# Two mixture-of-experts layers: the first token tiles through every expert, the rest routed

### What is the reference?

```python
def _L1_ffn_ref(x, w_router, w_up, b_up, w_down, b_down):      # 8 experts, hidden width 512
    logits = jnp.einsum('bsd,ed->bse', x, w_router)
    top_logits, idx = jax.lax.top_k(logits, K)                  # K = 2
    router_weights = jax.nn.softmax(top_logits, axis=-1)
    h = jax.nn.gelu(jnp.einsum('eud,bsd->bseu', w_up, x) + b_up[None, None], approximate=False)
    y = jnp.einsum('edu,bseu->bsed', w_down, h) + b_down[None, None]
    y_k = jnp.take_along_axis(y, idx[..., None], axis=2)
    return jnp.einsum('bskd,bsk->bsd', y_k, router_weights)

def _L3_ffn_ref(x, gate_w, expert_gate, expert_up, expert_down, shared_gate, shared_up, shared_down):  # width 352
    shared = _ffn(xf, shared_gate, shared_up, shared_down)      # silu(x gate) * (x up), then down
    probs = jax.nn.softmax(xf @ gate_w.T, axis=-1)
    topw, topi = jax.lax.top_k(probs, TOP_K)                    # TOP_K = 2
    topw = topw / (topw.sum(-1, keepdims=True) + 1e-20)
    ...                                                         # sum over experts of weight * _ffn(xf, expert)
    return (shared + routed).reshape(B, S, H)

x = x + _layernorm(_L1_ffn_ref(_layernorm(x), ...))             # and the same for layer 3
```

### What does the change do?

The first 4 token tiles of layer 1 and the first 2 of layer 3 (`DENSE`) go through all eight experts directly from the transposed tokens, and the result is summed with a weight per token and expert (`comb`, zero for experts not chosen). Only the other tiles are routed: 31 slot tiles in layer 1, 35 in layer 3; 24 and 28 scatters of rows. The dense items run one after the other on all engines, after the shared expert's four items in layer 3, and before the first slot tile. The logits' matmuls stand in the normalisation ahead, batch by batch behind the transposes. The two best experts are found by two rounds of maximum, comparison and first match instead of by comparing all pairs of experts. In layer 1 the down bias, which was one more matmul in each slot tile, becomes weights (transposed) times biases, once for all tokens. The results are read back by two queues, and summed batch by batch in the normalisation that follows.

```diff
-SLOT_TILES = B * S * TOP // P + E - 1
+DENSE = {1: 4, 3: 2}
+SLOT_TILES = {k: (T - n) * TOP + E - 1 for k, n in DENSE.items()}
-CHUNKS = (0, 3, 15, 27, SLOT_TILES)
+CHUNKS = {k: (0, 3, 11, 21, n) for k, n in SLOT_TILES.items()}
 # norm_stage, VectorE and TensorE
                 if post and n < B:
+                    if net.gather:
+                        net.gather(ve, n)
                     stats(0, n)
...
                     last.then_inc(xt_ready.sem, 1)
+                    if logits and g:
+                        pe.wait_ge(turned_act.sem, turned_act.at(g))
+                        logits(pe, g - 1)
+                if logits:
+                    pe.wait_ge(turned_dve.sem, turned_dve.at(1))
+                    logits(pe, B - 1)
 # SparseWeights
+    def logits(self, pe, g):
+        if g == 0:
+            pe.wait_ge(self.w_in.sem, self.w_in.at(16 * self.router_loads))
+        for t in range(g * TB, (g + 1) * TB):
+            last = pe.matmul(self.route_ps[:, 0, t * E:(t + 1) * E], self.net.xnT[:, t * P:(t + 1) * P], self.router[:, :], start=True, stop=True)
 # sparse_stage
+    shared = [(E, g * S, S) for g in range(B)] if gated else []
+    items = shared + [(e, 0, DT * P) for e in range(E)]
 # GpSimd
-            for t in range(T):
+            for t in range(DT, T):
                 for j in range(TOP):
                     po.indirect_dma_start(slots[:, :], ..., rows[:, j, t, :], None).then_inc(dispatched.sem, 16)
 # TensorE
+            def dense_hidden_of(s):
+                e, o, n_tok = items[s]
+                for n, m in enumerate(sizes):
+                    if s:
+                        pe.wait_ge(dense_hidden.sem, dense_hidden.at((s - 1) * NU + n + 1))
+                    for j in range(1 + int(gated)):
+                        c = j * hidden + n * P
+                        last = pe.matmul(dense_bank(n, j)[0:m, 0:n_tok], w.up[:, e, c:c + m], net.xnT[:, o:o + n_tok], start=True, stop=True)
+                    last.then_inc(dense_up.sem, 1)
+            def dense_result(s):
+                e, o, n_tok = items[s]
+                pe.wait_ge(dense_hidden.sem, dense_hidden.at((s + 1) * NU))
+                if s:
+                    pe.wait_ge(dense_added.sem, dense_added.at(s))
+                for t in range(n_tok // P):
+                    for n, m in enumerate(sizes):
+                        last = pe.matmul(ddown_ps[:, t * C:(t + 1) * C], d_hid[0:m, s % 2, n, t * P:(t + 1) * P], w.down[0:m, e, n, :], ...)
+                last.then_inc(dense_down.sem, 1)
...
-                if not gated:
-                    last = pe.matmul(down_ps(i), w.const[0:1, ...ones...], w.b_down[0:1, e, :], start=False, stop=True)
-            pe.wait_ge(w_in.sem, w_in.at(16 * w.router_loads))
-            for t in range(T):
-                last = pe.matmul(route_ps[:, t * E:(t + 1) * E], net.xnT[:, t * P:(t + 1) * P], w.router[:, :], start=True, stop=True)
...
+            dense_hidden_of(0)                       # ahead of the counts and ranks
...
+            for s in range(len(items)):
+                if s + 1 < len(items):
+                    dense_hidden_of(s + 1)
+                dense_result(s)
+                if not gated and s == 2:
+                    turn_comb()                      # 16 matmuls: weights by token turned to weights by expert
+                if not gated and s in (3, 4):
+                    bias_of(2 * (s - 3))             # 4 matmuls each
+                    bias_of(2 * (s - 3) + 1)
+            pe.wait_ge(dense_added.sem, dense_added.at(len(items)))
...
             turn(0)
 # VectorE: choose
+            def first_largest(values, j):
+                link(ve.tensor_reduce(red[:, j, :], values, AX_X, ALU.max))
+                link(ve.tensor_tensor(same[:, :, :], values, wide(red[:, j, :]), ALU.is_equal))
+                link(ve.tensor_tensor(same[:, :, :], same[:, :, :], first_of, ALU.mult))
+                link(ve.tensor_reduce(red[:, 4, :], same[:, :, :], AX_X, ALU.max))
+                return ve.tensor_tensor(chosen[:, j, :, :], same[:, :, :], wide(red[:, 4, :]), ALU.is_equal)
...
-            for g in range(B):
-                if g % 2 == 0:
-                    ve.wait_ge(results_in[g // 2].sem, results_in[g // 2].at(16 * TOP * 2))
-                ...                                  # sums of all batches, before the stage ends
+    def gather(ve, g):                               # called in the next norm_stage
+        if g not in sparse_batches:
+            return
+        ve.wait_ge(results_in[g].sem, results_in[g].at(16 * TOP))
+        a, b = max(g * TB, DT), (g + 1) * TB
+        for j in range(TOP):
+            net.dve.link(ve, ve.tensor_tensor(net.y[:, a:b, :], net.y[:, a:b, :], rows[:, j, a:b, 0:C], ALU.add))
```

More of the change, by code:

```diff
@@ L86, in __init__ @@
         self.spare = []
+        self.rows = self.sb(ctx, "pair_rows", [P, TOP, T, ROW], F32)
+        self.gather = None
     def sb(self, ctx, name, shape, dt=F32):
@@ L209, in _ @@
                 ve.wait_ge(xt_ready.sem, xt_ready.at(B))
-                ve.tensor_copy(*columns(B - 1))
+                ve.tensor_copy(*columns(B - 1)).then_inc(turned_dve.sem, 1)
         @block.scalar
@@ L236, in _ @@
                     ac.wait_ge(xt_ready.sem, xt_ready.at(n - 4))
-                    ac.copy(*columns(n - 5))
+                    ac.copy(*columns(n - 5)).then_inc(turned_act.sem, 1)
             if line:
@@ L283, in norm_stage @@
     normed_rest.close(B if pre else 0)
+    net.retire({"turned_act": B - 1 if pre else 0, "turned_dve": int(pre)})
+    if post:
+        net.gather = None
 class QkvWeights:
@@ L1387, in sparse_stage @@
     w_in, shared_in, expert_in, dispatched = w.w_in, w.shared_in, w.expert_in, net.sig("moe_dispatched")
-    slots_in = [net.sig(f"moe_slots_in{c}") for c in range(len(CHUNKS) - 1)]
+    slots_in = [net.sig(f"moe_slots_in{c}") for c in range(len(cuts) - 1)]
     returned = [net.sig(f"moe_returned{u}") for u in range(3)]
-    results_in = [net.sig(f"moe_results_in{u}") for u in range(2)]
+    results_in = [net.sig(f"moe_results_in{u}") for u in range(B)]
     slots_filled = net.sig("slots_filled")
+    rows = net.rows
@@ L1392, in sparse_stage @@
+    shared = [(E, g * S, S) for g in range(B)] if gated else []
+    items = shared + [(e, 0, DT * P) for e in range(E)]
+    sparse_batches = [g for g in range(B) if (g + 1) * TB > DT]
     with ExitStack() as ctx:
[L1393 to L1396, removed]
+        lg, ex, pr, rest, same = (net.sb(ctx, f"{n}{k}", [P, T, E]) for n in ("logits", "exp_logits", "prob", "unchosen", "same_value"))
+        red = net.sb(ctx, f"router_sums{k}", [P, 5, T])
@@ L1429, in _, with load_results, wait_returned @@
+        def load_results(q, j):
+            for g in sparse_batches:
+                a = max(g * TB, DT)
+                b = (g + 1) * TB
+                o = j * B * S
+                q.dma_start(rows[:, j, a:b, 0:C], pairs[o + a * P:o + b * P, :].rearrange("(t p) c -> p t c", p=P)).then_inc(results_in[g].sem, 16)
+        def wait_returned(q):
+            for u in range(3):
+                q.wait_ge(returned[u].sem, returned[u].at(16 * len(range(u, ST, 3))))
         @block.sync
         def _(sp):
-            slots = d[f"slots{k}"]
@@ L1432, in _ @@
-            sp.wait_ge(dispatched.sem, dispatched.at(16 * TOP * T))
-            for c, (a, b) in enumerate(zip(CHUNKS, CHUNKS[1:])):
+            sp.wait_ge(dispatched.sem, dispatched.at(16 * TOP * (T - DT)))
+            for c, (a, b) in enumerate(zip(cuts, cuts[1:])):
                 sp.dma_start(xs[:, a:b, :], slots[a * P:b * P, :].rearrange("(n p) r -> p n r", p=P)).then_inc(slots_in[c].sem, 16)
-            for u in range(3):
-                sp.wait_ge(returned[u].sem, returned[u].at(16 * (SLOT_TILES // 3)))
@@ L1437, in _ @@
-            pairs = d[f"pairs{k}"]
-            for g in range(B):
[L1439 to L1442, removed]
+            wait_returned(sp)
+            load_results(sp, 0)
         @block.gpsimd
         def _(po):
-            pairs, slots = d[f"pairs{k}"], d[f"slots{k}"]
+            po.memset(mask[:, 0:DT, :], 0.0)
@@ L1456, in _ @@
                                           rows[:, j, t, :], None).then_inc(dispatched.sem, 16)
-            for i in range(SLOT_TILES):
-                if i in CHUNKS:
-                    po.wait_ge(tokens_made.sem, tokens_made.at(chunk_of(i) + 1))
+            for i in range(ST):
+                if i in cuts:
+                    po.wait_ge(tokens_made.sem, tokens_made.at(chunk_of(k, i) + 1))
                 po.wait_ge(scaled.sem, scaled.at(i + 1))
@@ L1465, in _ @@
         def _(pe):
-            def shared_hidden_of(g):
+            def dense_hidden_of(s):
+                e, o, n_tok = items[s]
                 for n, m in enumerate(sizes):
[L1468 to L1473, removed]
@@ new lines, in dense_hidden_of @@
+                    last.then_inc(dense_up.sem, 1)
[6 more added lines that the diff above has]
```

(161 more changed lines are left out.)

186 lines of the change are left out of this document (95 added, 91 removed).

### Where does the old version spend its time?

How to read it: one execution, slowest core, us unless ns; L and a number is a source line. 1 busy time by engine, 2 the same in 40 slices (tenths; PEclk the granted TensorE clock), 3 DMA queues, 4 the chain that set the end, 5 groups by cost and what they waited for, 6 DMA issues and landing times. The chain is left out here.

```text
span 1713.9 us, 48547 instructions
## 1 busy us (share of the span) xinstructions
PE 1248.7 (73%) x19442; PEld 757.8 (44%) x19442; DVE 1064.0 (62%) x3426; ACT 765.4 (45%) x1346; POOL 407.2 (24%) x629
## 2 busy tenths in 40 slices
PE   4699999655999994099356999967677956166882
PEld 2144445330444453088321444445366842145882
DVE  5588884466888856033476888851754673752664
ACT  3166666351656665044331666673653533241222
POOL 3211110132111101733352111110240010525332
PEclk9599999565999995599775999988886977668996
DMA  3322220313222202130223222105203000023002
GB/s 105 105 77 78 79 76 9 125 59 115 77 82 82 77 12 106 50 82 29 84 69 108 80 85 86 60 19 25 109 1 53 0 3 0 31 104 100 26 26 85
DMA packets 83865, 110.38 MB, mean 64 GB/s; under 512 B 29291, under 2 KB 65691, under 8 KB 82562
## 3 DMA queue, kind: packets, MB, share of 16 engines
q1 hardware_dynamic: 64877, 65.13, 12.5%
q0 software_dynamic: 18256, 41.86, 9.1%
q10 hardware_dynamic: 549, 0.89, 0.2%
HBM read 84.05 MB, written 26.03 MB: 64 GB/s over the span
## 5 line engine op out<-in xcount | busy, mean ns | idle before, releaser
L825 DVE CUSTOM_DVE_ANT_0 biased_scores<-scores_ps,bias_strip 128x512 f32<-128x512 f32 x768 | 498.4, 688 | 130.5 <-PE scores_ps L707 105.8
L798 ACT ACTIVATE probs_t<-scores_t_ps 128x1024 f32<-128x1024 f32 x384 | 392.5, 1023 | 172.6 <-PE scores_t_ps L759 172.1
L707 PE MATMUL scores_ps<-k_split,q_split 48*128 48x512 bf16 x768 | 282.7, 418 | 72.5 <-DMA q_split<-q_scr 57.8
L715 PE MATMUL scores_t_ps<-q_split,k_split 51*128 51x512 bf16 x768 | 251.9, 396 | 0.0
L778 PE MATMUL out_t_ps<-probs_t,v_head 128*32 128x128 f32 x6144 | 242.9, 274 | 0.1
L759 PE MATMUL scores_t_ps<-bias_rows,flip 96*32 96x512 bf16 (+14 forms) x3072 | 220.7, 360 | 0.0
L778 PEld LDWEIGHTS out_t_ps<-probs_t,v_head 128*32 128x32 f32 x6144 | 177.8, 110 | 48.8 <-ACT probs_t L798 0.9
L707 PEld LDWEIGHTS scores_ps<-k_split,q_split 48*128 48x128 bf16 x768 | 67.5, 94 | 241.7 <-DVE neg_max L825 110.3
L1461 POOL DMA_INDIRECT pairs<-slot_result,slot_token x78 | 75.7, 971 | 143.8 <-DVE slot_result L1689 143.8
L1010 POOL DMA_DIRECT2D bias_rows<-bias_parts_scr x48 | 33.1, 691 | 275.5 <-PE scores_t_ps L759 275.5
L247 POOL TENSOR_TENSOR x_res<-x_res,y_sub 128x512 f32<-128x512 f32 x32 | 40.7, 1272 | 225.2 <-ACT y_sub L222 192.8
(11 more groups left out here) (336 smaller groups left out, 2210.0 us busy)
## 6 DMA issues: line engine op xcount, KB each, us to landing
bias_strip<-bias_scr POOLq DMA_DIRECT2D x48, 448.0 KB, 3.9
bias_rows<-bias_parts_scr POOLq DMA_DIRECT2D x48, 186.0 KB, 5.2
slots<-in_slot_fill SPq DMA_DIRECT2D x2, 2535.0 KB, 15.1
slot_rows<-slots SPq DMA_DIRECT2D x6, 780.0 KB, 7.3
q_split<-q_scr SPq DMA_DIRECT2D x93, 48.0 KB
k_split<-k_scr SPq DMA_DIRECT2D x90, 48.0 KB
rows<-pairs SPq DMA_DIRECT2D x16, 256.0 KB, 4.8
q_scr<-parts SPq DMA_DIRECT2D x12, 256.0 KB, 2.1
```

The lines of the kernel that those rows point to most:

```text
L707: pe.matmul(s_ps[:, w, :], qs[u][rows, y * P:(y + 1) * P], ks[u][rows, y // TB * S:(y // TB + 1) * S], start=True, stop=True).then_inc(sco ...
L715: pe.matmul(st_ps[:, 2 * (g % 2) + w, :], ks[u][rows, y * P:(y + 1) * P], qs[u][rows, y // TB * S:(y // TB + 1) * S], start=True, stop=Fal ...
L798: ac.activation(probs[:, j % 2, kt, :, :], st_ps[:, 2 * (g % 2):2 * (g % 2) + 2, :], ACT.Exp, scale=-1.0).then_inc(probs_made.sem, 1)
L825: ve.tensor_tensor_reduce(out=biased[:, w, :], in0=s_ps[:, w, :], in1=reversed_row(strip[u], last), scale=1.0, scalar=3e38, op0=ALU.add, o ...
```

### How long did it take before?

| what | value |
| --- | --- |
| median of 3 runs | 1721.9 us (1715.06 to 1722.93) |
| the profiled execution | 1715.74 us |
| its span | 1713.9 us, 48547 instructions |
| TensorE busy, matmuls / weight loads | 1248.7 us (73%) / 757.8 us (44%) |
| VectorE, ScalarE, GpSimd busy | 1064.0 us (62%), 765.4 us (45%), 407.2 us (24%) |
| slot-tile scatters to memory, both layers | x64, mean 977 ns |
| result scatters, both layers | x78, mean 971 ns |

### What happened to the run time?

New time over old: 0.9835, so faster.

The kernel after takes 1691.41 us (median; 1689.14 to 1692.69), the kernel before beside it 1718.91 us (1715.06 to 1722.93): a ratio of 0.9835, with a 95% interval of 0.9811 to 0.9859. That is 27.5 us less; the prediction was 1701 us in a range of 1687 to 1715.

What follows compares the result with a forecast made beforehand. TensorE was taken to bound the slot tiles. Layer 1: 33 us less, 13 later, 4 back, so 24 less; layer 3: 6 more or nothing; about 20 us less in sum, 1701 us, range 1687 to 1715.

Steps and rivals of the forecast that it cites:

- Direction and sum: Whole kernel: layer 1 24 us less, layer 3 6 us more or nothing, about 20 us less in sum.
- The two terms for a later start of the slot tiles: Ahead of the slot tiles: dense work makes them begin 13 us later in layer 1, about 20 us in layer 3.
- The slot tiles of layer 1, eight fewer and without the bias matmul: Layer 1 slot tiles: 31 at about 2.05 us, 64 us instead of 97, so 33 us less.
- The slot tiles of layer 3, four fewer: Layer 3 slot tiles: four tiles fewer at 2.72 us each are 11 us less.
- The start of the slot tiles in layer 1: Layer 1 before its slot tiles: dense items, biases, cold clock and ranking take 77 us, so they begin 13 us later.
- The start in layer 3: Layer 3 before its slot tiles: eight dense items cost 33 us behind the shared expert; start about 20 us later.
- The sums: Result sums overlapping loading and normalisation: give back about 4 us in layer 1, 3 us in layer 3.
- The strongest way to the other side: Dense stretch, broken by semaphore waits, keeps a low clock: 46 us more, about 1747 us; slower by over 0.5%: 0.09.

### Why was the prediction right, and where its terms were off?

The main cause of the measured gain is the down bias of layer 1, which was one more matmul in each slot tile of a loop that TensorE bounds. With no dense tiles anywhere the kernel took 1690.9 us with the bias outside the slot tiles, and 1705.6 us with it inside: 14.7 us, or 12.1 when each is set against the kernel before that ran beside it (gains of 24.6 and 12.5 us); the slot tiles themselves took 84.8 and 99.8 us. That is about half of the gain. Most of the rest is the earlier scatter of rows (the first slot tile begins 5.1 us sooner in layer 1 and 3.5 us in layer 3, in the kernel without dense tiles) and the sums in the next normalisation (1.4 and 2.3 us there); these two are read from its trace and were not undone one by one. With the dense tiles in place the bias work ahead of the slot tiles no longer fits into the wait. With the bias matmul put back there, layer 1 is 6.2 us longer in the trace, but the time rose by 12.0 us, so how much less it is worth there stays open. The dense tiles, in the sizes chosen, bring next to nothing: without any the kernel took 1690.9 us, with them 1691.4, and in the traces the two layers together are 27.4 us shorter without them and 27.3 with them. In layer 1 they save 5.6 us, in layer 3 they cost 5.7.

**Direction and sum.** Forecast was about 20 us less and a time of 1701 us, in a range of 1687 to 1715; 27.5 us less and 1691.4 us came. Layer 1 was to give 24 us and gave 27.3, layer 3 was to cost 6 us or nothing and cost nothing. The two terms for a later start of the slot tiles were both some 5 us too large, and both misses made the kernel faster than forecast. Code outside the two layers took back 4.1 us in the profiles, for which the forecast had no term; that this brought the time nearer to 1701 us is luck.

**The slot tiles of layer 1, eight fewer and without the bias matmul: 33 us less.** Right in size: 100.0 us became 68.8, so 31.2 less, and a tile takes 2.07 us on average, where 2.05 was forecast. Two terms in it were off: the 97 us set for the 39 tiles of before are a stretch that leaves out its ends, and all 39 take 100.0; and the bias matmul costs 0.38 us a tile (99.8 less 84.8 us, over 39 tiles), where 0.48, the time of its two instructions, was set.

**The slot tiles of layer 3, four fewer: 11 us less.** Right: 107.8 us became 96.3.

**The start of the slot tiles in layer 1, 13 us later.** Mis-sized: 8.0 us later. The dense items, the bias work and the ranking were to take 77 us and took 69.8, from 669.32 to 739.16 us, and all three parts were smaller: an item (one expert over the dense tokens) took 7.0 us instead of 7.4, so 56 instead of 59 for eight; the bias work took 5.7 us instead of 8; and the cold clock, the ranking and the last waits took 8 us instead of 10. The stretch began 2 us later than the 667 us set for it.

**The start in layer 3, about 20 us later.** Mis-sized: 14.9 us. A dense item of 256 tokens took 3.9 us from start to start, where 4.1 was forecast; that is 1.4 us over eight. What was left out is that the change has two hidden buffers in turn, where the shared expert had one: the up matmuls of its fourth batch now begin 7.83 us after those of the third (1517.05 to 1524.88), where it was 8.95 before (1544.66 to 1553.61). TensorE no longer waits for VectorE there, which is worth 1.1 us a batch. Against that, the logits and the ranking brought the second shared batch forward by 3.0 us only (39.8 to 36.8 us into the layer), where 5 was forecast. That the second buffer does it is read from the code and the traces; it was not undone by itself.

```profile
1553.61 2.84 PE L1471 MATMUL moe_ps<-xnT,w_up 128*128 128x512 f32 x6 [0.85 <-DVE shared_hidden L1651]
```

```profile
1517.05 5.32 PE L1517 MATMUL moe_ps<-xnT,w_up 128*128 128x512 f32 x12
1524.88 3.60 PE L1517 MATMUL moe_ps<-xnT,w_up 128*128 128x512 f32 x8
```

The first fence is from the timeline of before, the fourth batch; the second from that of after, the third and fourth batch. A group is 12 instructions; x6 and x8 are the part that lies in the stretch shown. The 0.85 us of idle time ahead of a batch is gone.

**The sums, 4 and 3 us less.** Right: 4.2 and 3.4. In layer 1 that rests in part on the dense tiles: with four of them it was 4.2 us, with two 3.0, with none 1.4. With four, the first batch needs no result read back, so its statistics can run at once.

**What the forecast did not see** is that its terms for the dense work nearly cancel on their own. It set the later start against the slot tiles as one sum, with the bias matmul in the same 33 us. Apart, eight slot tiles fewer are 16.0 us in layer 1, and the later start is 13.1 against the kernel without dense tiles. The dense work is free only as far as it fits into the wait for scattered rows. With two dense tiles in layer 1 and none in layer 3 it fits with 8.57 us to spare, and that kernel took 1677.5 us, 13 us less than without dense tiles.

**The strongest way to the other side, a dense stretch on a low clock (1747 us).** It did not come: the granted clock was 0.62 in the first 8 us of the layer 1 stretch, while TensorE came out of 21.7 us of short matmuls and waits at a mean of 0.59, and 1.00 in the 61.9 us that follow, with TensorE busy 59.39 of them; in layer 3 it was 0.96. The Trainium skill, "TensorE: Matmul & The Clock Gate", part 1 on the clock gate, says that "the default state is throttled, and activity releases the throttle"; the trace agrees here, with the clock at 0.50 in the idle 48.4 us of before and 1.00 once the dense items fill them.

### What carries over to other kernels?

Look first for what every turn of a loop on the bounding engine repeats and could be done once in a wait: here a matmul of some 0.4 us a tile was worth 12 to 15 us, and taking a fifth of that layer's tiles away by dense work 5.6. Work that is put into a wait must be sized to that wait: two dense tiles fitted into the one of layer 1 and four did not. A wait that other work already fills takes little: in layer 3 some 13 us were left, and eight items of 3.9 us overflowed it. When a change has several parts, undo the one that it is named after: here the time hardly moved.

### What was not expected of the hardware?

Between the end of layer 1 and the start of layer 3, in code that the diff does not touch, every profiled kernel with the change took 632 to 635 us, and the one profile of the kernel before 628.8. Most of it grows in the delta-rule layer, step by step. The clearest piece is one group of eight equal matmuls, before and then after:

```profile
1423.41 4.83 PE L2475 MATMUL mid_ps<-path_stats_t,gate_w1s 32*128 32x512 f32 x8 [0.66 <-ACT path_stats_t L2539]
```

```profile
1398.42 7.19 PE L2608 MATMUL mid_ps<-path_stats_t,gate_w1s 32*128 32x512 f32 x8 [0.66 <-ACT path_stats_t L2672]
```

Both follow, after two short groups of transposes, on some 20 us in which TensorE had nothing to do (19.34 and 20.22 us), and the same instructions took 2.4 us longer. The granted clock shows the difference: over this group it was 0.75 in the kernel before, as it stood at the higher of the two levels (1.2 and 2.4 GHz) from within the second group of transposes and fell to the lower one within the group of eight, with TensorE busy; in all six profiled kernels with the change it was 0.50 throughout, the lower level, and the group took 7.19 us in each. Why the rise was missing there was not tried, and with a single profile of the kernel before it may be chance. It takes back about 4 us of the 27.3.
